# The four score banks of attention worked as two halves, in sixteen steps instead of eight

## What was changed

S is worked as two halves of two banks (two experts) each. A turn has sixteen steps. In each, TensorE writes final scores of one half and, between the selection products and the final products of each token block, natural scores of the other half; the exponential and the reduction of a half each follow. The transposed maxima stand directly before the final scores in every fourth step. The other work is dealt out over the sixteen steps: one product for the tile bank after the scores, half of the values, and in seven steps a second product. The projection is split into two parts with a bank each, the statistics, the second normalisation and the waits are cut to match, and the copy of the last k goes from VectorE to ScalarE. scale and shift get two buffers. The diff, cut to its core:

```diff
 def attention_order():
-    jobs = [
-        [(0, "qk", 2, "k"), (0, "v", 1, 0)],
-        [(0, "turned", 1), (0, "qk", 3, "q"), (0, "v", 1, 1)],
-        [(0, "qk", 3, "k"), (0, "gates"), (1, "rows")],
-        [(-1, "spread", 0), (1, "qk", 0, "q"), (0, "turned", 2), (1, "router")],
-        [(-1, "spread", 1), (1, "qk", 0, "k"), (-1, "spread", 2)],
-        [(-1, "spread", 3), (1, "qk", 1, "q"), (0, "turned", 3)],
-        [(-1, "proj"), (1, "qk", 1, "k"), (1, "v", 0, 0)],
-        [(-1, "fin", 0), (1, "qk", 2, "q"), (1, "turned", 0), (-1, "fin", 1), (1, "v", 0, 1)],
-    ]
-    after_score = [
-        [(1, "normalise"), (1, "normalise again")],
-        [],
-        [(-1, "high part")],
-        [],
-        [(2, "load")],
-        [],
-        [],
-        [],
-    ]
-    after_first = [
-        [],
-        [(-1, "inverse", b) for b in range(NU)] + [(-1, "gate sums")],
-        [(-1, "low part"), (0, "residual"), (1, "scale")],
-        [],
-        [(1, "exp gates")],
-        [],
-        [(2, "statistics")],
-        [],
-    ]
+
+    first = {0: (0, "v", 1, 0), 1: (0, "v", 1, 1), 2: (0, "qk", 3, "q"), 3: (0, "qk", 3, "k"), 4: (1, "rows"),
+             5: (1, "qk", 0, "q"), 6: (1, "qk", 0, "k"), 7: (1, "qk", 1, "q"), 8: (1, "qk", 1, "k"),
+             9: (1, "v", 0, 0), 10: (-1, "spread", 3), 11: (-1, "proj", 0), 12: (-1, "fin", 0), 13: (-1, "fin", 1),
+             14: (1, "qk", 2, "q"), 15: (1, "qk", 2, "k")}
+    second = {1: (0, "gates"), 5: (1, "router"), 7: (-1, "spread", 0), 8: (-1, "spread", 1), 9: (-1, "spread", 2),
+              10: (1, "v", 0, 1), 11: (-1, "proj", 1)}
+    other = {0: [(0, "residual")], 1: [(-1, "inverse", 0)], 2: [(-1, "inverse", 1)], 3: [(-1, "inverse", 2)],
+             4: [(-1, "inverse", 3), (-1, "gate sums"), (2, "load")], 6: [(-1, "high part"), (-1, "low part")],
+             7: [(1, "exp gates")], 8: [(2, "statistics", 0)], 9: [(2, "statistics", 1)], 10: [(2, "roots")],
+             12: [(2, "normalise")], 13: [(2, "normalise again", 0)], 14: [(2, "normalise again", 1)]}
     order = []
-    for i in range(CH):
-        group, k = (0, i - 1) if i else (-1, CH - 1)
-        ahead = (0, "nat", i + 3) if i + 3 < CH else (1, "nat", i + 3 - CH)
-        order.append((0, "score", i))
-        order += after_score[i]
-        order.append(jobs[i][0])
-        order += after_first[i]
-        order.append((group, "value", k, 0))
-        early = Turn.reader(jobs[i][0]) == "dve"
-        if early:
-            order += [jobs[i][1], ahead, (group, "value", k, 1)]
-        else:
-            order += [(group, "value", k, 1), ahead, jobs[i][1]]
-        if i == 0:
+    for s in range(2 * CH):
+        if s % 4 == 2:
+            p = (s + 2) // 4
+            order.append((p // (CH // 2), "turned", p % (CH // 2)))
+        i = (s + 1) // 2
+        order.append((i // CH, "score", i % CH, (s + 1) % 2))
+        i = s // 2 + 3
+        order.append((i // CH, "nat", i % CH, s % 2))
+        order.append(first[s])
+        order += other.get(s, [])
+        i = (s - 1) // 2
+        order.append((i // CH, "value", i % CH, (s + 1) % 2))
+        if s == 0:
             order.append((-1, "sums"))
-        order += jobs[i][2:]
+        if s in second:
+            order.append(second[s])
     return order


...
     def banks(use):

         what = use[1]
         if what in ("score", "nat"):
-            return ("S",)
-        if what in ("rows", "qk", "v", "spread", "proj"):
+            return (("S", use[3]),)
+        if what in ("rows", "qk", "v", "spread"):
             return (0, 1)
         if what in ("router", "gates"):
             return (0,)
         if what == "turned":
             return (1,)
-        if what == "fin":
+        if what in ("proj", "fin"):
             return (use[2],)
...
+    def beside(self, use):
+
+        n = self.order.index(use) + 1
+        return self.order[n] if n < len(self.order) and self.order[n][1] == "nat" else None

...
-            def statistics(g):
-                x_in.wait(dve, g)
-                for b in range(NU):
+            def statistics(g, part):
+                if part == 0:
+                    x_in.wait(dve, g)
+                for b in (2 * part, 2 * part + 1):
                     last = nc.vector.bn_stats(stats[:, b, :], x[g.u][:, b, :])
                 last.then_inc(st_ok.sem, 1)
-                dve.wait_ge(st_ok.sem, st_ok.done(g))
-                dve.wait_ge(sc_ok.sem, sc_ok.done(g, 1))
-                dve.sem_inc(passed, 1)
-                for b in range(NU):
-                    last = nc.vector.bn_aggr(mv[:, b, :], stats[:, b, :])
-                last.then_inc(mv_ok.sem, 1)
+                if part == 1:
+                    dve.wait_ge(st_ok.sem, st_ok.done(g))
+                    dve.wait_ge(sc_ok.sem, sc_ok.done(g, 1))
+                    dve.sem_inc(passed, 1)
+                    for b in range(NU):
+                        last = nc.vector.bn_aggr(mv[:, b, :], stats[:, b, :])
+                    last.then_inc(mv_ok.sem, 1)

...
                     elif what == "nat":
-                        i = use[2]
+                        _, _, i, k = use
                         r, m = i % 2, mx[i // 2 % 2]
-                        dve.wait_ge(nat_ok.sem, nat_ok.at(g, i + 1))
-                        if r == 0 and not (isinstance(g.n, int) and g.n == 0 and i < CH // 2):
+                        dve.wait_ge(nat_ok.sem, nat_ok.at(g, 2 * i + k + 1))
+                        if (r, k) == (0, 0) and not (isinstance(g.n, int) and g.n == 0 and i < CH // 2):

                             p = i // 2
                             dve.wait_ge(wrote_bank, t.value((use[0], "turned", p - 2) if p >= 2
                                                             else (use[0] - 1, "turned", p + 2), "pe"))
-                        for k in range(2):
-                            nc.vector.tensor_reduce(m[:, 2 * k:2 * k + 2, NU * r:NU * r + NU],
-                                                    S[:, 2 * k:2 * k + 2, :].rearrange("p e (b s) -> p e b s", b=NU),
-                                                    AX.X, ALU.max, negate=True).then_inc(mx_ok.sem, 1)
+                        nc.vector.tensor_reduce(m[:, 2 * k:2 * k + 2, NU * r:NU * r + NU],
+                                                S[:, 2 * k:2 * k + 2, :].rearrange("p e (b s) -> p e b s", b=NU),
+                                                AX.X, ALU.max, negate=True).then_inc(mx_ok.sem, 1)
                     elif what == "turned":
                         p = use[2]
                         written(dve, t, use)
-                        dve.wait_ge(s_ok.sem, s_ok.at(g, 2 * p - 2))
+                        dve.wait_ge(s_ok.sem, s_ok.at(g, 4 * p - 4))
                         read(t, nc.vector.tensor_copy(mxT[p % 2][:, :], bank[:, 1, 0:P]), use)
...
                     elif what == "score":
-                        i = use[2]
-                        act.wait_ge(s_ok.sem, s_ok.at(g, i + 1))
+                        _, _, i, k = use
+                        act.wait_ge(s_ok.sem, s_ok.at(g, 2 * i + k + 1))
                         act.wait_ge(a_ok.sem, a_ok.at(g, 2 * (i - 1)))
-                        for k in range(2):
-                            nc.scalar.activation(pt[i % 2][:, 2 * k:2 * k + 2, :], S[:, 2 * k:2 * k + 2, :], ACT.Exp,
-                                                 scale=SCALE).then_inc(e_ok.sem, 1)
+                        nc.scalar.activation(pt[i % 2][:, 2 * k:2 * k + 2, :], S[:, 2 * k:2 * k + 2, :], ACT.Exp,
+                                             scale=SCALE).then_inc(e_ok.sem, 1)
                     elif what == "value" and use[3] == 1:
...
                     if other[1] == "score":
-                        pe.wait_ge(e_ok.sem, e_ok.at(g, 2 * (other[2] + 1)))
+                        pe.wait_ge(e_ok.sem, e_ok.at(g, 2 * other[2] + other[3] + 1))
                     elif other[1] == "nat":
-                        pe.wait_ge(mx_ok.sem, mx_ok.at(g, 2 * (other[2] + 1)))
+                        pe.wait_ge(mx_ok.sem, mx_ok.at(g, 2 * other[2] + other[3] + 1))
...
+            def natural_ready(t, use):
+                free(t, use, (use[0], "qk", use[2] // 2, "q"), (use[0], "qk", use[2] // 2, "k"))
+
+            def natural(use, b):
+
+                _, _, i, k = use
+                for e in (2 * k, 2 * k + 1):
+                    last = nc.tensor.matmul(S[:, e, tokens(b)], qkT[0][rows_of(e), i, tokens(b)],
+                                            qkT[1][rows_of(e), i, tokens(b)], start=True, stop=True)
+                return last
+
             def body(t):
+                done = []
...
                         wrote(last)
-                    elif what == "nat":
-                        i = use[2]
-                        free(t, use, (use[0], "qk", i // 2, "q"), (use[0], "qk", i // 2, "k"))
+                    elif what == "nat" and use not in done:
+                        natural_ready(t, use)
```

(82 more changed lines are left out.)

## The program it belongs to

```python
xn = (x - mean) / jnp.sqrt(var + EPS) * norm_w
gate = jax.nn.softmax(xn @ router_w.T + router_b, axis=-1)
xc = xn.reshape(B, T, C, DC)                      # C = 4 feature chunks of DC = 64
qkv = jnp.einsum('btcd,ekd->btcek', xc, qkv_w)    # E = 4 experts, H = 2 heads of 32
...
attn = jnp.einsum('bcehtd,bcehsd->bcehts', q, k) * scale
attn = jax.nn.softmax(attn, axis=-1)
y = jnp.einsum('bcehts,bcehsd->bcehtd', attn, v)
...
y = jnp.einsum('btced,eod->btceo', y, proj_w) + proj_b[None, None, None, :, :]
out = jnp.einsum('btceo,bte->btco', y, gate).reshape(B, T, D)
return residual + out @ out_w.T
```

## The kernel as it stood

| | before |
|---|---|
| measured time, median of 3 | 5562.29 us |
| the profiled execution's own time / its span | 5566.11 us / 5564.3 us |
| TensorE busy / its granted clock | 4849.6 us (87%) / 0.947 |
| VectorE busy | 2729.0 us (49%) |
| ScalarE busy | 1951.2 us (35%) |
| reductions of S (line 1818), x512, mean | 601.1 us, 1216 ns |
| exponentials of S (line 1889), x512, mean | 496.4 us, 1021 ns |
| idle of ScalarE before the exponentials | 497.9 us |
| copies of oT (one per group) in the window 4000 to 4800 us | 10 |

### Profiler output for the unedited kernel

How to read it: one execution, slowest core, us unless ns; L and a number is a source line. 1 busy time by engine, 2 the same in 40 slices (tenths; PEclk the granted TensorE clock), 3 DMA queues, 4 the chain that set the end, 5 groups by cost and what they waited for, 6 DMA issues and landing times. The chain is left out here.

```text
span 5564.3 us, 121964 instructions
## 1 busy us (share of the span) xinstructions
PE 4849.6 (87%) x49748; PEld 3694.4 (66%) x49748; DVE 2729.0 (49%) x5445; ACT 1951.2 (35%) x2675; POOL 1123.4 (20%) x1220
## 2 busy tenths in 40 slices
PE   6777786999999959999997888888888888888887
PEld 5666675888888848888885555555555555555554
DVE  4555653222222248778784444444544454445453
ACT  1111111111111125555553444444444444444443
POOL 2332332111111123444341111110111011101110
PEclk8888887999999979999998999999999999999999
DMA  3444332122112112212211000000000000000000
GB/s 75 66 66 66 66 68 79 54 60 63 57 58 51 35 60 65 66 57 64 64 60 34 10 15 16 17 13 17 13 17 17 14 13 17 14 17 13 17 13 13
DMA packets 200941, 222.60 MB, mean 40 GB/s; under 512 B 23696, under 2 KB 183440, under 8 KB 200528
## 3 DMA queue, kind: packets, MB, share of 16 engines
q1 hardware_dynamic: 182624, 178.46, 12.3%
q0 software_dynamic: 17920, 37.84, 2.8%
HBM read 128.10 MB, written 88.29 MB: 39 GB/s over the span
## 5 line engine op out<-in xcount | busy, mean ns | idle before, releaser
L1818 DVE TENSOR_REDUCE d_mx<-d_S 128x8 f32<-128x1024 f32 x512 | 601.1, 1216 | 514.4 <-PE d_S L1991 514.3
L1889 ACT ACTIVATE d_pt<-d_S 128x1024 f32<-128x1024 f32 x512 | 496.4, 1021 | 497.9 <-PE d_S L2010 497.9
L855 PE MATMUL b_yp<-b_w,b_mid 128*128 128x256 f32 x2560 | 562.1, 380 | 2.0 <-issue 1.4
L855 PEld LDWEIGHTS b_yp<-b_w,b_mid 128*128 128x128 f32 x2560 | 483.1, 190 | 74.6 <-issue 10.6
L2007 PE MATMUL d_S<-d_mxT,d_sel 32*128 32x128 f32 x4096 | 331.8, 313 | 212.6 <-DVE d_mx L1818 120.2
L1287 PE MATMUL c_yp<-c_w,c_hid 128*128 128x256 f32 x2048 | 464.9, 380 | 0.9 <-DVE c_x L1187 0.9
L1287 PEld LDWEIGHTS c_yp<-c_w,c_hid 128*128 128x128 f32 x2048 | 384.2, 190 | 65.2 <-issue 16.1
L2007 PEld LDWEIGHTS d_S<-d_mxT,d_sel 32*128 32x128 f32 x4096 | 207.5, 191 | 290.7 <-DVE d_mx L1818 186.2
L766 ACT ACTIVATE b_mid<-b_mp,b_b 128x512 f32<-128x512 f32 x160 | 110.3, 689 | 807.7 <-PE b_mp L129 807.7
L2010 PE MATMUL d_S<-d_qT,d_kT 32*128 32x128 f32 x8192 | 386.8, 304 | 0.0
L1991 PEld LDWEIGHTS d_S<-d_kT,d_qT 32*128 32x128 f32 x8192 | 252.4, 186 | 161.9 <-issue 128.1
(11 more groups left out here) (206 smaller groups left out, 9082.0 us busy)
## 6 DMA issues: line engine op xcount, KB each, us to landing
expert_rows<-b_y SPq DMA_DIRECT2D x40, 512.0 KB, 2.7
a_x<-in_x SPq DMA_DIRECT2D x32, 512.0 KB, 7.9
x_rows<-a_x SPq DMA_DIRECT2D x32, 512.0 KB, 6.9
x1n_rows<-a_x1n SPq DMA_DIRECT2D x32, 512.0 KB, 8.7
b_w<-in_ew SPq DMA_DIRECT2D x16, 1024.0 KB, 5.5
c_x<-x_rows SPq DMA_DIRECT2D x32, 512.0 KB, 3.9
x_rows<-c_x SPq DMA_DIRECT2D x32, 512.0 KB, 2.9
d_x<-x_rows SPq DMA_DIRECT2D x32, 512.0 KB, 3.8
```

Of the source, the lines that this page charges most:

```text
L855: last = nc.tensor.matmul(yp[g.u][t // 2][:, t % 2, :], mid[g.u][:, f, t * P:(t + 1) * P], w2[e.u][:, f, :], start=(f == 0), stop=(f == FT ...
L1818: nc.vector.tensor_reduce(m[:, 2 * k:2 * k + 2, NU * r:NU * r + NU], S[:, 2 * k:2 * k + 2, :].rearrange("p e (b s) -> p e b s", b=NU), AX. ...
L1889: nc.scalar.activation(pt[i % 2][:, 2 * k:2 * k + 2, :], S[:, 2 * k:2 * k + 2, :], ACT.Exp, scale=SCALE).then_inc(e_ok.sem, 1)
```

## Forecast, written ahead of the run

The prediction took TensorE to bound attention, busy 690.44 of 800 us, with only its idle time to win. From 5562 us it took 67 for idle time and added 55 for row groups: 5550 us, range 5450 to 5650.

## On the chip

The edit cost 0.59% of the run time.

The changed kernel takes 5596.81 us (median of 4 runs, 5594.92 to 5609.83) against 5563.91 us of the kernel before in the same runs: ratio 1.0059, 95% interval 1.0044 to 1.0073. It is slower by 0.6%.

The account below looks back on a forecast made before the run.

Parts of the forecast that it names:

- The idle time removed: TensorE's idle time in attention, 11.0 us per turn, was to fall by some 2 us per turn, 67 us in 32 turns.
- the wait for the maxima: TensorE's wait before one chunk's final scores, 37.3 us in 50 times, 3.7 us per turn, was to go.
- the exposure of the transposes: Four transposes of maxima directly before the scores needing them: 4.3 us per turn of waiting against 2.8 before.
- the one transpose that finds the bank taken: The transpose of maxima finding the bank still read by a spread product was to wait 1.5 to 2 us.
- The other waits for the tile bank: TensorE's remaining waits for the tile bank were to stay near 2 us a turn.
- the 55 us allowed: Added cost of unevenly filled row groups in the interleaved scores, taken between nothing and 100 us.
- two bounds: Interleaved scores: 3 us per turn, 100 us, if the fuller row groups pace a block; nothing if the instruction count does.
- The prediction's way to a slower time: Row groups cost the full 100 us, transposes expose 1.4 us at all four places, idle stays: some 5650 us; slower 0.42.

## Looking back

### Why the prediction was wrong

The forecast was 5550 us, a gain of 12; the kernel takes 5597, a loss of 33. The time lies in the range, the direction was wrong. That it came within 47 us is luck: one cost left out (some 130 us) and one taken 27 us too small met a gain taken 117 us too small.

**The main cause of the loss is TensorE's clock, a term that the sum did not have.** The mean granted clock falls from 0.947 to 0.926. In a turn of 80 us TensorE spends 11.2 us at 1.2 instead of 2.4 GHz, before 2.9; at half speed that costs up to half of the 8.3 us more, 4.1 us a turn and 130 us in 32 turns. The stretches start in three places. Behind the last transpose of maxima, where TensorE now waits 1.48 us for VectorE to read the bank, they are new (4.2 us a turn). Behind the router, whose sixteen passes of four columns now stand directly before a transpose, they grew from 0.6 to 2.7 us a turn, and behind the idle time at the end of the program's loop, once in two turns, from 2.2 to 4.2. Filling the wait at the transpose with products of no use, VectorE's reading as long as before, brought the kernel from 0.6% slower to 0.25% faster. Moving that one transpose ahead of the spread product (the product that spreads the inverse sums for VectorE to multiply y with) made it 1.0% faster than before (5497.97 us), and with 64 columns per router pass as well 1.5% (5469.05 us). In the old order 64 columns per router pass brought only 0.2%. Every fall between 3200 and 5400 us in the changed kernel came behind one of these three stretches of little streaming, and useless products held the clock up. The Trainium skill, "TensorE: Matmul & The Clock Gate", section "What's actually happening", says that the throttled state is the default and that activity releases it; this trace agrees. Two things stay open. The old order had two waits of 1.4 us in every turn, and only one of these 56 was followed by a fall, while 24 of the 28 new waits were; the new one stands among other work, and which of it matters was not tried. Nor was it tried why the stretches at the loop's end grew.

**The idle time removed was under-estimated, because two waits were read wrongly.** The prediction said that the wait for the maxima (3.7 us a turn) goes and that four transposes, each directly before the scores that need it, take most of it back: 2 us net, 67 us in all. TensorE's idle time fell from 10.8 to 5.0 us a turn, 5.8 us net and 184 us in all. The wait for the maxima did go. The step that failed is the exposure of the transposes. The description of the change, that the transposed maxima stand directly before final scores, is true but misleads: these are the second half of the chunk before, which reads the maxima of the pair before. The scores that need the new ones come a step later. In all 110 transposes between 3200 and 5400 us the selections (the products that add the maxima to the scores) start before VectorE has copied what was transposed, and TensorE never waits for that copy. In the old order it did, 1.4 us in two places of a turn, once with the copy behind a whole reduction in VectorE's queue. So the step from 2.8 us to a forecast 4.3 was in truth one from 2.8 to 1.5, the wait of the one transpose that finds the bank taken. (From its own prices, three clean ones of 0.6 us and one of 1.5 to 2, the forecast would be 3.3 to 3.8 us; 4.3 comes out only if the fourth pays both.) That one wait was named and sized rightly, but its price in clock, half of 4.2 us a turn, was larger than the wait. The other waits for the tile bank, said to stay near 2 us a turn, fell from 2.5 to 1.0.

**The row groups cost more than the 55 us allowed.** A row group is the quarter of TensorE's array that one expert's scores use. In the mixed block two experts have a selection and a final product, the other two only a natural one. The prediction gave two bounds, 100 us if the fuller pair of row groups paces the block and nothing if the number of instructions does, and took the middle. The fuller pair paces it: the scores of a token block take 0.34 us with ten instructions, and 0.34 us with twelve when the emptier pair is filled up. As each expert also has its own bank, bank and row group cannot be told apart here. Scores of a chunk take 3.08 us against 2.65. TensorE's work at full clock, what is left of a turn without idle time and half of the time at the lower clock, grew by 2.6 us a turn, 82 us in 32 turns, somewhat less than these 0.43 us times eight. Where the difference of 0.8 us went was not tried, and no run took this cost away.

The corrected terms per turn: 79.0 before, less 5.8 idle, plus 2.6 for the row groups, plus 4.1 for the clock, 79.9 us, measured 79.96. The sum closes by construction, as the 2.6 is a remainder; what supports it is the pitch of the scores (0.34 us) and that the remainder stayed between 69.4 and 69.9 us when the transpose, the router or both were mended. The prediction's way to a slower time went by the transposes and the row groups; only the second was real.

### What to carry to other kernels

What a wait costs is not its length alone: one of 1.48 us on the engine that sets the time cost more by the clock behind it than by itself. Look in the rows at the clock behind every place where the new order puts a wait or narrow products, and move one of them, or put wide products between, before judging a rewrite. Before pricing a copy as exposed, look which later instruction reads it; the next one in the list may still read the old buffer. Where small products share the array by row groups, give every group the same number of passes in each block; here a block of scores lasted as long with two groups emptier as with all four filled.

### What the runs showed of the hardware

Busy time is no measure of what keeps the clock up: the router's passes fill 1.95 us without a gap, and the clock often fell behind them with 4 columns each and not with 64, at the same weight load of 192 ns. Six useless products of 128 columns in a wait of 1.48 us were worth some 50 us. On the array, selections for four experts start within 0.01 us of each other on separate row groups and cost no more than two. The Trainium skill, "TensorE: Matmul & The Clock Gate", section "The mechanism", describes that products on different tiles of the array overlap, which these rows agree with.
